# Unused products ahead of two waits of TensorE in a decoder layer on one core

**Profile.** The page is one execution under the profiler, slowest core; times in us unless marked ns, Lnnn a source line. Parts: engine busy times, 40 slices in busy tenths (PEclk is TensorE's granted clock), DMA queues, the critical chain, the costliest instruction groups (busy, mean ns, idle before and its releaser), DMA issues. The chain is left out here.

```text
span 1429.3 us, 45221 instructions
## 1 busy us (share of the span) xinstructions
PE 1083.5 (76%) x17314; PEld 758.0 (53%) x17314; DVE 930.3 (65%) x2328; ACT 798.2 (56%) x1768; POOL 1012.3 (71%) x1032
## 2 busy tenths in 40 slices
PE   5877777778888888899888888741888988888440
PEld 2544444445555555555554455531878887778100
DVE  3677677786666667668888989642444455445685
ACT  2233333368887888788665665310555555545255
POOL 2677777775666665555677878875787888878698
PEclk9677777777777778899988988655999999999655
DMA  4344221212232232222212122111222222221353
GB/s 112 84 131 117 85 62 51 62 47 61 63 86 80 79 86 63 66 67 55 62 49 69 58 62 64 36 44 53 63 74 66 69 72 71 72 68 54 110 149 102
DMA packets 136018, 104.37 MB, mean 73 GB/s; under 512 B 19307, under 2 KB 130412, under 8 KB 135772
## 3 DMA queue, kind: packets, MB, share of 16 engines
q1 hardware_dynamic: 127388, 84.10, 21.5%
q0 software_dynamic: 8416, 17.38, 3.6%
HBM read 37.38 MB, written 26.75 MB: 45 GB/s over the span
## 5 line engine op out<-in xcount | busy, mean ns | idle before, releaser
L719 POOL TENSOR_TENSOR Plo<-P 128x1024 f16<-128x1024 f32 x192 | 363.7, 1894 | 251.4 <-ACT P L680 174.2
L1087 ACT ACTIVATE G<-bank,we 128x128 f32<-128x128 f32 x540 | 154.1, 368 | 143.9 <-PE bank L1064 143.9
L1114 POOL DMA_INDIRECT expert_rows<-yo,ix x135 | 170.9, 1266 | 42.1 <-POOL ix L1108 23.5
L465 PE MATMUL bank<-Vh,P 64*128 64x17 f16 (+1 forms) x3072 | 141.3, 171 | 69.5 <-POOL Plo L719 69.2
L1064 PE MATMUL bank<-hTb,we 128*128 128x128 f32 x1080 | 153.6, 287 | 44.1 <-issue 28.0
L465 PEld LDWEIGHTS bank<-Vh,P 64*128 64x128 bf16 x3072 | 124.2, 96 | 95.4 <-issue 47.0
L769 DVE TENSOR_REDUCE mx<-bank 128x16 f16<-128x1024 f32 x128 | 156.9, 1226 | 16.2 <-PE bank L422 14.0
L1096 DVE COPY we<-wx 128x1156 f32 x135 | 122.2, 905 | 68.6 <-DVE yo L1102 61.1
L1064 PEld LDWEIGHTS bank<-hTb,we 128*128 128x128 f32 x1080 | 135.0, 196 | 58.8 <-issue 36.2
L641 ACT ACTIVATE Kz<-kh,col 128x512 f16<-128x512 f16 x256 | 163.1, 713 | 0.1
L737 POOL DMA_INDIRECT block_rows<-xs,slots x128 | 130.0, 1016 | 37.1 <-issue 34.7
(11 more groups left out here) (159 smaller groups left out, 2391.2 us busy)
## 6 DMA issues: line engine op xcount, KB each, us to landing
Qz<-qh SPq DMA_DIRECT2D x192, 64.0 KB
Kst<-kh SPq DMA_DIRECT2D x192, 64.0 KB, 2.0
xrow<-block_rows SPq DMA_DIRECT2D x135, 65.0 KB
y_t<-expert_rows SPq DMA_DIRECT2D x16, 512.0 KB, 4.1
Qz<-ql SPq DMA_DIRECT2D x96, 64.0 KB
Kst<-kl SPq DMA_DIRECT2D x96, 64.0 KB, 2.0
xs<-x SPq DMA_DIRECT2D x16, 256.0 KB, 3.4
cg<-ctxt SPq DMA_DIRECT2D x16, 256.0 KB, 3.1
```

The lines of the kernel that those rows point to most:

```text
L465: pe.matmul(o, up[rows_b, cs], Vh[g % 3][rows_b, t, c, 0:nv], start=True, stop=False)
L719: pool.tensor_tensor(Plo[n % 2][:, :], P32[n % 2][:, :], upper(n), ALU.subtract).then_inc(f_Pl.of(n), 1)
L1087: i = act.activation(G[b][:, c, :], bank[:, 2 + p, c * P:(c + 1) * P], ACT.Gelu_apprx_tanh, bias=we[b][:, B1 + c:B1 + c + 1])
L1114: pool.indirect_dma_start(ydst[:, :], bass.IndirectOffsetOnAxis(ix2[s % 4][:, :], 0), yo[s % 2][:, :], None).then_inc(b_sc.of(s), 16)
```

**Starting point.**

| | us |
|---|---|
| median of 3 timed runs | 1430.68 (1429.87 to 1431.65) |
| the profiled execution, its own time | 1430.61 |
| span of the profiled execution | 1429.3 |
| PE busy | 1083.5 (76%) |
| PEld busy | 758.0 (53%) |
| DVE busy | 930.3 (65%) |
| ACT busy | 798.2 (56%) |
| POOL busy | 1012.3 (71%) |
| mean granted clock of PE | 0.814 |

**Task.**

```python
# retention
scores = einsum('bhsd,bhtd->bhst', Q, K) / sqrt(8)
retained = einsum('bhst,bhtd->bhsd', scores * decay_mask, V)
normed = layernorm(retained) * gamma + beta
x = layernorm(x + (normed * sigmoid(x @ Wg + bg)) @ Wo + bo)
# cross attention over ctx (same length), softmax
x = layernorm(x + softmax(q(x) k(ctx)' / sqrt(8)) v(ctx) @ wo.T + b)
# causal self attention, then a mixture of 8 experts, top 2
h = layernorm(x + softmax(causal(q k' / sqrt(8))) v @ w_o) * g1 + b1
x = layernorm(layernorm(h + moe(h)) * g2 + b2)
```

**Patch.** A new helper issues products that nobody reads: ident (128 x 128) as the stationary operand, the first columns of W as the moving one, float32, into a part of PSUM that the next product of PE overwrites with start=True. It is called in two places. In retention, each tile's sums have ahead of their wait for the low part one such product into each of the two halves they are about to write, of 256 columns each. For the softmax kinds, `pe_second` at k = 0 waits for Vl of the group before (for the residual of an older one where there is none) and for the last copy of mT, then issues two products of 512 columns into `bankB`, and only then waits for the maxima. The first weights product also waits for W, which has long been waited for.

```diff
--- before.py
+++ after.py
@@ -406,6 +406,12 @@
 
 
 
+    def pe_keep_clock(o, times):
+
+
+        for _ in range(times):
+            pe.matmul(o, ident[:, :], W[:, 0:4, :].rearrange("p w n -> p (w n)")[:, 0:o.shape[1]], start=True, stop=True)
+
     def pe_scores(n):
         g, t, m = n // GT, n % GT, n - NG * GT
         if t == 0:
@@ -427,6 +433,7 @@
         g, t = n // GT, n % GT
         if n == 0:
             pe.wait_ge(s_set, settings)
+            pe.wait_ge(l_first, 16)
         if t == 0:
             pe.wait_ge(*l_Q(g))
             pe.wait_ge(*l_K(g))
@@ -454,6 +461,9 @@
             pe.wait_ge(*f_Vl(g))
         if t % 2 == 0:
             pe.wait_ge(*f_O(n // 2 - 1))
+        if kind(g) == "ret":
+            for b in range(2):
+                pe_keep_clock(bank[:, PV_BANK + b, (t % 2) * 256:(t % 2) * 256 + 256], 1)
         pe.wait_ge(*f_Pl(n))
         up, lo = upper(n), Plo[n % 2]
         for c in range(8):
@@ -541,10 +551,10 @@
 
         if k == 0 and begun(g - 2) and kind(g - 2) != "ret":
             m = softmaxed(g - 2)
+            pe.wait_ge(*(f_Vl(g - 1) if begun(g - 1) else f_r(g - 5)))
+            pe.wait_ge(*f_mTs(m - 1))
+            pe_keep_clock(bankB, 2)
             pe.wait_ge(*f_max(GT * m + GT - 1))
-            if begun(g - 1):
-                pe.wait_ge(*f_Vl(g - 1))
-            pe.wait_ge(*f_mTs(m - 1))
             for t in range(GT):
                 i = pe.matmul(bankB[0:32, t * P:(t + 1) * P], mx[m % 2][:, t, :], ident16[:, :], start=True, stop=True)
             i.then_inc(f_mT.of(m), 1)
```

**Outcome.** Run time went down by 1.5%.

The changed kernel takes 1409.92 us (median of 4 executions, 1404.25 to 1413.82) beside 1431.16 us for the kernel before (1429.87 to 1432.28): a ratio of 0.9854 [0.9815, 0.9894]. It is faster by about 21 us. In a second batch it took 1415.94 beside 1433.61, 0.9878 [0.9841, 0.9916]. The forecast was 1402 us in a range of 1388 to 1424.

What follows compares the result with a forecast made beforehand. No engine was taken as full: cross loops over TensorE then ScalarE, retention mostly over other engines, with slow-clock stretches. Terms -18.3 + 5.1 + 0 - 12.2 - 3 = -28.4 from 1430.6 gave 1402 us, range 1388 to 1424.

Steps and rivals of the forecast that it cites:

- the falls stay and the products are hidden: Rival: the clock pattern stays and the products only cover waits, so the time is 1430 us; chance 0.07.
- The price of a product: Queue time of an added 512-column product on TensorE: 1.0 us at 2.4 GHz, 2.0 at 1.2 GHz.
- Retention, -12.2 us: Eleven steady retention groups go from 18.21 to 17.1 us each, mainly because K comes earlier at full clock.
- Cross, -18.3 us: Thirteen cross groups go from 17.11 to 15.7 us each; bounds -12 and -25.
- with the clock up all groups are alike: Step in cross: every one of the 13 groups takes the 15.7 us worked out for one group.
- The overlap, +5.1 us: Where cross and self overlap, the clock gives nothing and the pair costs 0.85 us in about 6 groups.
- Self, 0 us, between -8 and +6: Self stage stays as long: the router's wait is not filled; bounds a third of 24 us gained, or 0.85 lost in 7 groups.
- TensorE paces little: Step in self: DVE is busy 137 of 159 us, so TensorE sets little of the time.
- The edges, -3 us: Retention's first groups and retention into cross: about six groups gain 0.5 us each; bounds -6 and 0.
- only cross gains: Rival: retention's clock pattern stays and its 12 us go, giving 1414 us; chance 0.15.
- everything gains: Rival: self gains 8 us too, giving 1394 us; chance 0.08.
- the products are late: Rival: unused products delay real ones in TensorE's queue while the clock pattern stays, giving 1460 us; chance 0.12.

Runs made afterwards that it cites:

- e3: Changed kernel without the pair of products at the maxima, only the retention products left; 1417.10 us, 0.9895 of the kernel before.
- e12: Changed kernel with the pair only for cross's maxima, none for self's and no retention products; 1418.37 us, 0.9908 of the kernel before.
- e1: Changed kernel without any unused products, only the new order of waits left; 1430.52 us beside 1432.56 for the kernel before.
- e6: Changed kernel with the pair moved behind the wait for the maxima; 1437.63 us, 1.0026 of the kernel before.
- e11: The changed kernel again, unedited, run as a comparison on the same chip; 1415.94 us, 0.9878 of the kernel before.
- e4: Changed kernel with the pair only for cross's maxima, retention products kept; 1406.58 us, 0.981 of the kernel before.
- e2: Changed kernel without the retention products, only the pair at the maxima left; 1431.84 us, 0.9992 of the kernel before.
- e8: Changed kernel with two more products of 512 columns ahead of the router's wait in self; 1400.03 us, 0.9756 of the kernel before.
- e5: Changed kernel with the pair only for self's maxima, no products in retention or cross; 1436.07 us, 1.0011 of the kernel before.
- e7: Changed kernel with one product of 512 columns instead of two at the maxima; 1398.50 us, 0.9723 of the kernel before.
- e9: Changed kernel with one product at the maxima and two added ahead of the router's wait in self; 1387.05 us, 0.9652 of the kernel before.

**Why the prediction was right, and where it was off.**

- **The clock falls behind waits and filling them holds it.** Right, and shown: 0.74 to 0.98 in retention and 0.80 to 0.98 in cross, each with its own products alone (e3, e12) and neither without them (e1). The rival "the falls stay and the products are hidden" is out. Idle time is not the whole of it: in e6 the wait of 2.12 us stayed and work behind it still held the clock in part. With the rival goes the rule of the Trainium skill that was weighed there, TensorE: Matmul & The Clock Gate (Why this matters for your kernels): waits of 2.03 and 1.56 us, shorter than those that it warns of, stood where the clock fell here, and filling them ended most of the falls.
- **The price of a product** was taken as 1.0 us at 2.4 GHz, from the row of the Q product. Measured: the pair takes 1.92 us start to start, 0.96 each. The forecast lateness of L559 was 0.85 us and it is 0.78. The estimate by the Trainium skill's TensorE: Matmul & The Clock Gate (Back-to-back issue gap) and FP8 and Floating Point Precision (TensorE Precision Notes), 0.86 us, was too low; the row was nearer. (By that estimate cross would have gained 1.7 us a group and not the 1.8 that the prediction says: two products cost 0.28 us less than the 2.0 taken, on 1.41.)
- **Retention, -12.2 us.** The steady group was forecast at 17.1 us and is 17.13. The first two groups of the stretch still have a fall (19.2 and 18.3 us), so the profiled execution gives -8.3; in e3 and e11 the same groups give -11.1 and -11.2. Right in mechanism and size.
- **Cross, -18.3 us.** The clean group was forecast at 15.7 us and is 15.6. The step that was mis-sized is "with the clock up all groups are alike": three of 13 take 17.25 us, where the clock falls during the pair itself, and -14.8 came of it. These falls are not chance of one execution: the six profiles with the pair in cross have them in 3, 4, 5, 8, 8 and 8 groups of 13. In the profiles of e11, e4, and of e12, e2 and e8 (-6.9 or -7.0 in each of the three) cross gave -13.1, -11.9 and about -7, so that only two of the six reach the bound of -12 that was named. The bound had taken the best group of before, 16.16 us, for all thirteen, and a group in which the clock falls under the pair takes 17.25.
- **The overlap, +5.1 us.** A steady group went from 16.36 to 17.14 us, +0.78 for a forecast of 0.85: the price is as worked out. The stretch shows only +1.6, because it has five groups and not six, because the first of them took 17.4 us before and 16.5 after, and because the fourth took 16.9 already. That the clock is at 1.00 there, so that the products can give nothing, was in part the luck of the profile read: in e1 and e3, which have no product there, it falls in two groups, the clock is 0.94 and the same five groups take 87.4 to 87.5 us, one more than with the pair.
- **Self, 0 us, between -8 and +6.** This is the term that was wrong: +6.8, just outside its bounds. Both ends of the estimate had looked at the mean clock and at L559's lateness. The lateness costs nothing (K starts 11.2 us behind Vl in both), and the mean clock hardly moved (0.86 to 0.88). "TensorE paces little" there was the wrong step: a slow K or output product delays qh and with it the group. What counted was *where* in the group the slow stretch lies. The pair kept the clock up at the maxima, but the router's wait stayed, and behind it the slow 6.7 us now come at the same place of every group, over K and over the output product, which both lie ahead of qh; before, they hit one of the two or neither. e4 (self back at 202.4), e5 (210.0 with that pair alone) and e8 (197.2 with the router's wait filled) show it. In the stage it is 8.4 us over nine profiles; how much of that the median of the whole kernel shows stays open between the 1.8 us of e5 and the 12 us of e2 against e12.
- **The edges, -3 us.** They gave -5.8, within the bounds: -1.3 at the start and -4.5 from retention into cross, where e3, which has only retention's products, has 89.6 us for 93.7 and e12, without them, 93.4. So it is the products of retention that act there.
- **The rest, 0 us.** It came out at -3.8. It isn't the change's: among kernels that are the same there it lies between 540 and 555 us.

The forecast was right in its direction and its range. Its point was 8 us low of the median. In the profiled execution the sum was 4.1 us off: cross +3.5, self +6.8 and retention +3.9, against -3.5 in the overlap, -3.8 in the rest and -2.8 at the edges. So part of the nearness is terms that cancel. Of the rivals, "only cross gains" and "everything gains" did not occur, and "the products are late" did only in e6, which puts them behind the wait.

What the prediction did not ask is whether the pair had the right length. Two products are 1.92 us in a wait of some 1.1 us (2.03 less the 0.90 ahead of Vl); one fits (e7, 1398.50 us), and with the second wait filled too the median is 1387.05 us (e9), more than twice the gain of the change.

**What to carry to other kernels.**

Where the granted clock falls behind a wait of TensorE, unused products in the wait can pay, but size them to what is left of it at the point where they can start, since whatever runs over makes the real product late by that much. Look for every wait in the period of the loop: when one is filled and another is not, the slow stretch may only be moved, and it can land on work that is on the path. And judge such a change by many executions and by stage times: one group at its best says only what a clean one costs.

**What the runs showed of the hardware.**

- **A clock that locks to the loop.** In self of the changed kernel the fall comes at the same place in each of the last five groups, 10.1 us behind Vl, and all take 23.9 us; in e2, e5 and e11 the same length is reached after a few groups. In self of the kernel before the groups vary from 21.5 to 23.3 us. In cross of the kernel before, groups of 16.2, 17.0 and 18.1 us repeat.
- **A fall has no fixed length.** In cross before, the slow stretch is 3.4, 6.8 or 10.2 us in these three groups, and the group is longer as it is; in self before it is between 3.4 and 10.2 us, and in retention up to 13.6.
- **What the falls cost in cross.** Six profiles have the same pair there: with the clock falling in 3, 4 and 5 groups of 13 the stage takes 207.6, 209.3 and 210.5 us (changed, e11, e4), with 8 it takes 215.4 to 215.5 (e2, e8, e12).
- **Spread.** Single executions of the kernel before lie between 1422.92 and 1443.35 us, those of the changed kernel between 1404.25 and 1418.66. Cross explains up to 8 us of that between kernels with the same pair. The part behind attention, where all kernels are the same, spreads by more: 540.1 us in e1, 555.3 in e2. What makes that wasn't tested.
- **Added work holds the clock in part even when the wait stays.** With 2.12 us idle ahead of the pair the clock in cross was 0.93, not 0.80 (e6), and in self, with 1.36 us idle ahead of it, 0.96, not 0.86.
- **A product that meets the fall.** The pair takes 3.48 us for 1.98 when the clock drops under it, and in e8 3.24 us at the router's wait: the filler is itself the first to pay.
